# Two attentions of a decoder block regrouped: four self heads on array quarters, two cross heads on row halves

**Profile.** One profiled execution on the slowest core, in us unless ns is written; L12 is line 12 of the kernel. 1 busy time (PEld: TensorE's weight loads), 2 busy tenths in 40 slices (PEclk: granted clock), 3 DMA queues, 4 the chain that ended last, 5 costly groups with the idle time before them and its releaser, 6 DMA issues.

```text
span 4086.4 us, 141198 instructions
## 1 busy us (share of the span) xinstructions
PE 3755.1 (92%) x51008; PEld 3043.0 (74%) x51008; DVE 3133.3 (77%) x4905; ACT 3230.8 (79%) x8954; POOL 2555.4 (63%) x3259
## 2 busy tenths in 40 slices
PE   5999699996899999999899999999989999899995
PEld 5888688885677777777777777777777777677774
DVE  6999544444788878888888887888888888888883
ACT  4888577774788888888788888888888888888883
POOL 3333332223777777777777777777777777777772
PEclk9999899998999999999999999999999999999998
DMA  2000000000121111211112111121111211111111
GB/s 84 0 0 0 5 0 0 0 0 21 25 53 39 38 33 44 55 36 39 32 42 55 35 36 37 39 58 33 38 40 37 54 38 36 42 32 39 39 34 43
DMA packets 128661, 134.17 MB, mean 33 GB/s; under 512 B 72001, under 2 KB 81474, under 8 KB 127170
## 3 DMA queue, kind: packets, MB, share of 16 engines
q1 hardware_dynamic: 128066, 126.27, 12.8%
HBM read 23.46 MB, written 2.10 MB: 6 GB/s over the span
## 4 chain that ended last, share of the span: by engine, by line
PE 56%; issue 14%; DVE 8%; ACT 7%; POOL 7%; SPq 4%; DMA 3%; ACTq 0%; DVEq 0%; POOLq 0%
PE bank L1403 6%; PE bank L1670 6%; PE bank L1654 5%; PE bank L1631 5%; PE bank L1405 5%; PE bank L1404 5%; PE bank L1681 4%; PE bank L1472 4%; PE bank L1450 3%; DVE tu L1214 3%; ACT P L916 2%; PE bank L1484 2%; SPq L461 2%; POOL rsb L594 2%; PE bank L1510 2%
## 5 line engine op out<-in xcount | busy, mean ns | idle before, releaser
L594 POOL TENSOR_TENSOR rsb<-tu 128x512 f32<-128x512 f32 x768 | 1009.8, 1318 | 191.2 <-DVE tu L1214 129.2
L1214 DVE TENSOR_TENSOR tu<-bank,tabs 128x1024 f32<-128x1024 f32 x768 | 917.9, 1220 | 170.4 <-ACT sq L880 63.5
L916 ACT ACTIVATE P<-bank,nb,rn 128x64 f32<-128x64 f32 x3072 | 959.9, 455 | 7.5 <-POOL nb L616 7.5
L556 POOL TENSOR_TENSOR P<-P,ri 128x512 f32<-128x512 f32 x256 | 266.1, 1039 | 590.1 <-DVE ri L1121 590.1
L1403 PE MATMUL bank<-W_high,yTh 128*128 128x512 f32 x1152 | 535.4, 465 | 57.5 <-DVE tu L1214 30.3
L632 POOL TENSOR_TENSOR P<-P,ri 128x1024 f32<-128x1024 f32 x192 | 367.4, 1913 | 296.7 <-DVE ri L1249 293.9
L1631 PE MATMUL bank<-ident,rsb 128*128 128x128 f32 x3072 | 455.4, 279 | 10.0 <-ACT KT L898 5.7
L1405 PE MATMUL bank<-W_high,yTl 128*128 128x512 f32 x1152 | 459.0, 398 | 5.8 <-issue 5.7
L1404 PE MATMUL bank<-W_low,yTh 128*128 128x512 f32 x1152 | 457.9, 397 | 0.0
L1631 PEld LDWEIGHTS bank<-ident,rsb 128*128 128x128 f32 x3072 | 350.4, 141 | 110.8 <-issue 54.9
L625 POOL TENSOR_TENSOR rsb<-rsb,rn 128x512 f32<-128x512 f32 x384 | 400.8, 1049 | 6.3 <-issue 2.4
(11 more groups left out here) (138 smaller groups left out, 8544.4 us busy)
## 6 DMA issues: line engine op xcount, KB each, us to landing
QP<-PTs SPq DMA_DIRECT2D x672, 64.0 KB, 2.0
V<-PTs SPq DMA_DIRECT2D x672, 64.0 KB, 2.0
W<-attn_w_dram SPq DMA_DIRECT2D x5, 1536.0 KB, 7.0
xs<-XB SPq DMA_DIRECT2D x48, 128.0 KB
xs<-XB SPq DMA_DIRECT2D x48, 127.0 KB
W<-attn_w_dram SPq DMA_DIRECT2D x5, 512.0 KB, 4.1
F<-up_w_dram SPq DMA_DIRECT2D x6, 384.0 KB, 7.4
XA<-x_dram SPq DMA_DIRECT2D x4, 512.0 KB, 6.1
```

The costliest lines, as they stand in the source:

```text
L594: pool.tensor_tensor(r, t[:, 0], t[:, 1, :, ::-1, :], ALU.add).then_inc(C.rsum.sem, 1)
L916: e = act.activation(pv[:, h], SPS[r][:, c * 2 * WIN:(c + 1) * 2 * WIN].rearrange("t (b k) -> t b k", b=2), ACT.Exp, bias=nb[:, r * 8 + c: ...
L1214: dve.tensor_tensor(t, ps, tb, ALU.mult).then_inc(C.rotated.sem, 1)
```

**Old kernel.**

- time, median of 3: 4078.18 us
- profiled execution: its time, its span: 4088.25 us, 4086.4 us
- granted TensorE clock, mean: 0.983
- PE busy: 3755.1 us (92%)
- DVE busy: 3133.3 us (77%)
- ACT busy: 3230.8 us (79%)
- POOL busy: 2555.4 us (63%)

**Reference program.**

```python
x = x + self_attn(layernorm(x), Wq, Wk, Wv, Wo, bo)    # 16 heads of 8, causal
x = x + cross_attn(layernorm(x), ctx, Wq, Wk, Wv, Wo)  # 16 heads of 64, no mask
x = x + six_layers(layernorm(x), ...)

def self_attn(x):
    Q, K, V = heads(x @ Wq), heads(x @ Wk), heads(x @ Wv)
    s = einsum('bhqd,bhkd->bhqk', Q, K) / sqrt(8)
    w = softmax(where(causal, -1e6, s))
    return einsum('bhqk,bhkd->bhqd', w, V).reshape(b, s, 128) @ Wo + bo
```

**Modification.** In self-attention the weights of Q and K are laid out so that each head's 8 columns start a block of 32. Projected Q and K then hold four heads in the four row quarters; slot `c*4+b` is row quarter `b` of chunk `c`. The scores of all 16 heads go to four banks, one for each row quarter. DVE subtracts the row maximum into a tile of its own, ACT takes the exponential in two passes of 1024 elements, and DVE sums them. V is repeated 4 times instead of 16 and weighed into four column quarters, and the output projection uses 32x32 tiles of the array. In cross-attention the zeros in Q go, each pair of heads uses the two row halves of the array into two banks, the bias comes straight from a negated maximum, the copy of the output moves from ACT to DVE, and the turns are reordered with smaller lags.

```diff
+                def rowmax(w, b):
+                    n = w.n
+                    dve.wait_ge(C.scores.sem, C.scores.of(n, 1))
+                    dve.tensor_reduce(mx[:, b * 4:(b + 1) * 4], SQUAD[b][:, :].rearrange("t (c k) -> t c k", c=4), AX.X,
+                                      ALU.max, negate=True).then_inc(C.rowmax.sem, 1)
+                def below(w, b):
...
+                    dve.tensor_tensor(PS[p].rearrange("t (c b k) -> t c b k", c=4, b=4)[:, :, b],
+                                      SQUAD[b][:, :].rearrange("t (c k) -> t c k", c=4),
+                                      mx[:, b * 4:(b + 1) * 4].unsqueeze(2).to_broadcast([T, 4, T]),
+                                      ALU.add).then_inc(C.below.sem, 1)
+                def total(w, h):
...
+                    dve.wait_ge(C.prob.sem, C.prob.of(n, h + 1))
+                    dve.tensor_reduce(rs[:, h * 8:(h + 1) * 8],
+                                      PS[p][:, h * 2 * BANK:(h + 1) * 2 * BANK].rearrange("t (s k) -> t s k", k=T),
+                                      AX.X, ALU.add).then_inc(C.total.sem, 1)
+                def gather(w):
...
+                    dve.tensor_reduce(OT[:, 0:T].rearrange("f (s x) -> f x s", s=4),
+                                      OS[p].rearrange("f (x s r) -> f x s r", s=4, r=4), AX.X, ALU.add)
...
+                def turn_self(t):      # DVE
+                    t.run(below, 1, 3)
+                    t.run(gather, 3)
+                    t.run(total, 1, 0)
+                    t.run(recip, 1, 0)
+                    t.run(total, 1, 1)
+                    t.run(rowmax, 0, 0)
+                    t.run(rowmax, 0, 1)
+                    t.run(update, 3)
+                    t.run(recip, 1, 1)
+                    t.run(below, 0, 0)
+                    t.run(below, 0, 1)
+                    t.run(rowmax, 0, 2)
+                    t.run(rowmax, 0, 3)
+                    t.run(below, 0, 2)
+                def exps(w, h):        # ACT, self
...
+                    act.wait_ge(C.below.sem, C.below.of(n, 4))
+                    pv = PS[p][:, h * 2 * BANK:(h + 1) * 2 * BANK]
+                    act.activation(pv, pv, ACT.Exp, scale=float(DH_SELF ** -0.5)).then_inc(C.prob.sem, 1)
+                def scores(w):         # PE, self
...
+                    for c in range(4):
+                        for b in range(4):
+                            row = slice(32 * b, 32 * (b + 1))
+                            mm = pe.matmul(SQUAD[b][:, c * T:(c + 1) * T], QTS[p][row, c * T:(c + 1) * T],
+                                           KTS[p][row, c * T:(c + 1) * T], start=False, stop=c == 3)
+                def weigh_v(w, c):
...
+                    for b in range(4):
+                        v0, k = (4 * c + b) * 32, (c % 2) * BANK + b * T
+                        mm = pe.matmul(PROJ[1][32 * b:32 * (b + 1), c * T:(c + 1) * T], VS[p][:, v0:v0 + 32],
+                                       PTs[:, k:k + T], start=True, stop=True)
+                def project_out(w):
...
+                    pe.matmul(YSELF, ones[:, :], BO[:, :], start=True, stop=False)
+                    for r in range(4):
+                        for b in range(4):
+                            row = slice(32 * b, 32 * (b + 1))
+                            mm = pe.matmul(YSELF[row, :], OT[row, r * 32:(r + 1) * 32],
+                                           SW[row, WO_SELF_AT + r * D:WO_SELF_AT + (r + 1) * D],
+                                           start=False, stop=r == 3)
-                def scores(w, g):      # PE, cross (and self) before
...
-                        mm = pe.matmul(bank[:, i * T:(i + 1) * T], QP[:, (p * H + h) * T:(p * H + h + 1) * T],
-                                       KT[:, (p * 8 + c) * T:(p * 8 + c + 1) * T],
-                                       start=not masked, stop=(not masked or i == GH - 1))
+                def scores(w, j):      # PE, cross
...
+                    pe.wait_ge(C.prob.sem, C.prob.of(n, 2) if j else C.prob.before(n, NG))
                     for i in range(GH):
+                        a = p * 8 * T + (4 * j + i) * T
+                        for r in range(2):
+                            half = slice(64 * r, 64 * (r + 1))
+                            mm = pe.matmul(SPS[r][:, i * T:(i + 1) * T], QP[half, a:a + T], KT[half, a:a + T],
+                                           start=True, stop=True)
+                    mm.then_inc(C.scores.sem, 2)
-                pool.memset(QP[:, :], 0.0).then_inc(qp_zero, 1)
```

More of the change, by code:

```diff
@@ L54 @@
 ATTN_COLS = WO_AT + (INNER // 128) * D
+OUT_LAG = 3
+WV_AT = 2 * BANK
+WO_SELF_AT = WV_AT + D
+SELF_COLS = WO_SELF_AT + BANK
 B1_AT = 3 * D
@@ L158, in build @@
         XTP = YPS[:, 0:T]
-        RESULT = {"self": YPS[:, 0:D], "cross": OTP[:, 0:D]}
+        YSELF, YCROSS = PROJ[0][:, 0:D], YPS[:, 0:D]
+        OS = [sq[:, p * BANK:(p + 1) * BANK] for p in range(2)]
+        SQUAD = [YPS, SPS[0], SPS[1], OTP]
+        SW = tu[:, 0:SELF_COLS]
+        QTS = [QP[:, p * BANK:(p + 1) * BANK] for p in range(2)]
+        KTS = [KT[:, p * BANK:(p + 1) * BANK] for p in range(2)]
+        VS = [V[:, p * BANK:(p + 1) * BANK] for p in range(2)]
+        PS = [P[:, :], QP[:, H * T:2 * H * T]]
+        PTX = [PTs[:, :], tu[:, 0:2 * BANK]]
         YLOC = OTP[:, 0:D]
@@ new lines, in build, with __init__, c @@
+        class CrossCounters:
+            def __init__(self):
+                def c(what, per_unit=1):
+                    return Counter(sem(f"cross_{what}"), per_unit)
+                self.xT_ps, self.proj_ps, self.scores = c("xT_ps"), c("proj_ps", QKV_CHUNKS), c("scores", NG)
+                self.probT_ps, self.av_ps, self.y_ps = c("probT_ps", NG), c("av_ps", 2), c("y_ps")
+                self.tensor = [self.xT_ps, self.proj_ps, self.scores, self.probT_ps, self.av_ps, self.y_ps]
+                self.yT_sb, self.qk_sb, self.v_sb, self.prob = c("yT_sb"), c("qk_sb", 4), c("v_sb", 2), c("prob", NG)
+                self.scalar = [self.yT_sb, self.qk_sb, self.v_sb, self.prob]
+                self.negmax, self.recip, self.probT = c("negmax", NG), c("recip", NG), c("probT", NG)
+                self.oT_sb, self.updated = c("oT_sb", 2), c("updated")
+                self.vector = [self.negmax, self.recip, self.probT, self.oT_sb, self.updated]
@@ L260, in spread_of @@
                 return 16 * SCATTERS * ((n + CREDIT) // 2 + 1)
-        CS, CC, CL = Counters("self"), Counters("cross"), LocalCounters()
+        CS, CC, CL = SelfCounters(), CrossCounters(), LocalCounters()
         def give_credit(eng, counted):
@@ L534, in norm_pass, with self_attention @@
                     pool.tensor_tensor(rstd[:, a], rstd[:, a], powc[:, a], ALU.pow).then_inc(ln_rstd, 1)
-            def attention(C, kind, base, src, after):
+            def self_attention(after):
+                C = CS
                 pool.wait_ge(pass_done, after)
-                if kind == "cross":
-                    pool.memset(QP[:, :], 0.0).then_inc(qp_zero, 1)
-                    pool.wait_ge(ctx_sem, 16)
                 def stage(w):
@@ L546, in stage, with normalise, pick, cross_attention @@
                     hold(pool)
[L547 to L550, removed]
+                    pool.tensor_copy(xa[:, 0:D], cols(XB, u * D, D)).then_inc(C.staged.sem, 1)
+                def normalise(w, h):
+                    n, p = w.n, w.p
+                    pool.wait_ge(C.recip.sem, C.recip.of(n, h + 1))
+                    pv = PS[p][:, h * 2 * BANK:(h + 1) * 2 * BANK].rearrange("t (s k) -> t s k", k=T)
+                    pool.tensor_tensor(pv, pv, ri[:, h * 8:(h + 1) * 8].unsqueeze(2).to_broadcast([T, 8, T]),
+                                       ALU.mult).then_inc(C.probn.sem, 1)
+                def pick(w):
+                    n, p = w.n, w.p
+                    pool.wait_ge(C.o_sb.sem, C.o_sb.of(n, 1))
+                    s = OS[p].rearrange("f (x r) -> f x r", r=4)
+                    pool.tensor_tensor(s, s, pickmask[:, :].unsqueeze(1).to_broadcast([128, 128, 4]),
+                                       ALU.mult).then_inc(C.picked.sem, 1)
+                def turn_self(t):
+                    t.run(stage, 0)
+                    t.run(normalise, 2, 0)
+                    t.run(pick, 3)
+                    t.run(normalise, 2, 1)
+                pipeline(pool, 0, turn_self, MAX_LAG["self"])
+            def cross_attention(after):
+                C = CC
+                pool.wait_ge(pass_done, after)
+                pool.wait_ge(ctx_sem, 16)
+                def stage(w):
+                    n, u = w.n, w.u
+                    pool.wait_ge(C.xT_ps.sem, C.xT_ps.before(n, 1))
+                    hold(pool)
+                    pool.tensor_copy(xa[:, 0:D], cols(XB, u * D, D))
+                    pool.tensor_copy(xa[:, D:2 * D], cols(CTX, u * D, D)).then_inc(C.staged.sem, 1)
                 def normalise(w, g):
@@ L557, in normalise, with turn_cross @@
```

(224 more changed lines are left out.)

322 lines of the change are left out of this document (99 added, 223 removed).

**After the run.** Run time went down by 2.9%.

| | before | after |
|---|---|---|
| time, median | 4077.03 us (4 runs) | 3956.15 us (4 runs) |
| ratio, 95% interval | | 0.9705, 0.9687 to 0.9724 |
| profiled span | 4086.4 us | 3961.9 us |
| granted TensorE clock, mean | 0.983 | 0.977 |
| self-attention, first transpose to last update | 38.0 to 445.3 = 407.3 us | 38.0 to 367.1 = 329.1 us |

The change made the kernel 121 us faster. In the two profiled executions the span fell by 124.5 us: 78.2 in self-attention, 49.6 in cross-attention, 3.7 in the gaps around it (the zeroing of the query tile is gone), less 7.0 that the layers took more.

The account below looks back on a forecast made before the run. PE was taken to set the pace in both attentions, with DVE almost as full in self-attention. 4078 - 54 (self) - 48 (cross) + small losses at tighter hand-offs gave 3980 us, 8 in 10 between 3930 and 4035.

Parts of the forecast that it names:

- Matmul records at 50 ns instead of 132 in self-attention: Self-attention on PE: scores and weighting, 32 records each a unit, overlap on array quarters and fall from 8.4 to 3.2 us.
- The DVE side of self-attention: Self-attention on DVE: 9.2 us of work a unit, exponentials priced at 1 us; 10.6 us a unit expected, 54 us saved.
- PE's added work: Self-attention on PE: six more full matmuls for q and k, 1.6 us, and output projection in 16 small ones, 1.3 us.
- Cross-attention: Cross-attention on PE: 32 scores records fall from 132 to about 85 ns, 1.5 us a unit, 48 us in all.
- The zeroing of the query tile: Cross-attention's query tile: its zeroing goes too, saving some 3 us.
- Slower through small tiles run one after another, at 4240 us: Strongest way to slower: small tiles in series at full-size price, self PE near 18 us a unit; slower given 0.06.

**Why the prediction was right, and which term was mis-sized.**

The kernel went from 4077.0 to 3956.2 us (ratio 0.9705). The forecast was 3980 us with 3930 to 4035 as its range, 98 us less than 4078; it came out 121 us less. The main cause of the gain is that neighbouring small matmuls run at once on different quarters or halves of the array. The number that shows it: with the same scores matmuls in an order that puts neighbours on the same rows, the kernel took 4063.9 us on a chip where the kernel before took 4085.9 and the changed one by its ratio would take 3965. With the weighting in one column quarter at a time it took 4045.1 us. In the trace of self-attention the step from start to start of 16 heads' scores went from 3.56 to 1.10 us a unit and that of the weighting from 3.57 to 1.47.

- **Matmul records at 50 ns instead of 132 in self-attention.** The forecast took one price for scores and weighting. They measured 37 and 53 ns. From start to start a unit's scores went from 3.56 us, four bursts of eight records as this one of the kernel before, to 1.10 us, a factor of 3.2:

```profile
242.78 1.05 PE L1472 MATMUL bank<-KT,QP 128*128 128x128 f32 x8
243.67 0.60 PE L1484 MATMUL bank<-ident,P 128*128 128x128 f32 x4
```

  Inside a burst the factor is four, as four records start together every 0.112 us. The rest goes at the ends: the second group of four starts 0.10 us later than that, and the matmuls of another shape behind the burst 0.20 instead of 0.11 us after its last record.
- **The DVE side of self-attention, the term that was mis-sized.** The forecast let DVE set the pace after the change: 9.2 us of DVE work a unit and 1 us of waiting for the exponentials, which make 10.2, and another 0.4 us without a stated source, against about 10 us for PE; hence 10.6 us a unit and 54 us saved. That was the wrong engine. Measured were 9.6 us a unit (two units from 199.75 to 218.95 us, by DVE's update), PE busy for 49.1 of 50 us, and 78 us saved. PE waited only 2.0 us between 100 and 300 us. DVE was busy 44.1 of 50 us, 8.5 us a unit, since two passes over 512 elements back to back took 1.20 us from start to start, not 1.36. It waited 14.7 us in 21 units for the exponentials, 0.7 us each, and work and waits together fitted into the 9.6 us that PE needed. When PE was relieved of the four mask matmuls, self-attention lost only 11.7 of about 27 us, and PE's waits, 10.0 us in 200, were then for ACT's copies of the transposed probabilities. So the next limit is close by, but by these waits it is not the DVE chain.
- **From the unit to the stage.** By the unit, 12.3 - 9.6 = 2.7 us, 32 units would save 87 us, and the stage saved 78. The first update came 5.5 us later after the stage's start than before (36.8 against 31.3 us), and in the last 16 us, while the pipeline emptied, the granted clock was 0.52, against 1.00 at the end of the stage before.
- **PE's added work.** Six more full matmuls and an output projection in 16 small ones were charged 1.6 and 1.3 us. A group of four full projections took 0.88 us from start to start, so 1.3 us more in all, and the 16 small output matmuls took about 1.0 us from start to start. PE came to 9.6 us a unit where the forecast had about 10. This step held.
- **Was the lighter DVE enough by itself?** No, but it was needed. With the mask multiplication left out of the old pick step, the kernel before gained 18 us and its PE became full (49.97 of 50 us). The other way round was not run. An estimate from the kernel before: DVE was busy for 46.45 of 50 us, 11.4 us of each 12.3 us unit, so faster matmuls with the old DVE work could have taken off 0.9 us a unit at most, not 2.7.
- **Cross-attention.** Forecast 1.5 us a unit, 48 us; measured 1.73 us a unit (15.74 us between starts of the same burst before, 14.01 after) and 49.6 us for the stage. Scores gave about 1.6 us (3.8 to 2.2 us a unit from start to start), at 73 ns a record instead of the 85 forecast, and the weighting another 0.3 because its bursts doubled to 16 records, which the forecast did not count. Against 32 periods of 1.73 us the stage lost some 6 us where the pipeline fills and drains. PE stayed at 50 of 50 us, as forecast. With only the order of its matmuls swapped the stage took 504.7 us, so 38.9 of the 49.6 hang on the overlap.
- **The zeroing of the query tile** was put at 3 us; the gap between the two attentions fell from 24.4 to 21.0 us, and POOL's busy time in it from 11.6 to 8.1.
- **Slower through small tiles run one after another, at 4240 us.** It did not happen with the order that the kernel has. It is what the two regrouped kernels approach: with one group of matmuls each in series they lost 96 and 76 us of the 121, and both stayed below the kernel before. No run had both in series. The sum behind 4240 is off by its own terms: (18 - 12.3) x 32 is 182 us, which makes 4260. In the same way 22 cross units in 350 us are 15.9 us each, not 15.8; neither changes the forecast.
- **Not foreseen: the layers took 7 us more,** with unchanged code. Windows of the kernel before, then of the kernel after, from the first rotation to the end:

```profile
1022.70:4086.40 3063.70, 2862.76 (x43672) 2255.74 (x43670) 2493.33 (x3360) 2519.97 (x6324) 2223.68 (x2865) 0.99 0.17 40
```

```profile
891.20:3961.90 3070.70, 2874.20 (x43672) 2265.68 (x43670) 2469.91 (x3360) 2527.56 (x6324) 2233.19 (x2865) 0.98 0.17 40
```

The counts of records are the same; the granted clock is 0.98 instead of 0.99. Over the whole kernel it was 0.977 to 0.980 in all four executions after, and 0.982 to 0.985 in seven of the kernel before. Why it was lower is open, and so is whether it explains the 7 us.

The Trainium skill, TensorEngine Tiling (Array Packing), Key Properties, says that different tiles can load weights and multiply in parallel. The swapped loops bear that out: 1.10 against 2.74 us for the same 16 matmuls. The same section of the Trainium skill says that a change of the tiling mode drains the engine. The trace shows a small price where the shape changes: a full-size mask matmul is followed after 0.22 us by another full-size one and after 0.31 us by a 128x32 one. These are the rows of the kernel after:

```profile
203.21 0.38 PE L1536 MATMUL bank<-masks,identb 128*128 128x512 bf16 x1
203.43 1.05 PE L1522 MATMUL bank<-yT,tu 128*128 128x128 f32 x8
204.32 0.38 PE L1536 MATMUL bank<-masks,identb 128*128 128x512 bf16 x1
204.63 0.43 PE L1569 MATMUL bank<-PTs,V 128*32 128x128 f32 x8
```

All 61 such changes between 100 and 300 us took 0.31 us. That the price is that of a drain is not shown.

**What to carry to other kernels.**

Heads that use a quarter or half of the array are cheap only if each matmul lies in another quarter than the one before it; the order of the loops around the scores was worth 96 us here, and a small tile alone nothing. Keep matmuls of one shape together in long bursts: each change of shape cost about 0.1 us more than the next matmul of the same shape, and the cross-attention's weighting fell from 82 to 69 ns a record when its bursts doubled. Price a small matmul by busy time over count, never by its mean duration. When two engines are both near full, relieving one gives only about the difference between them (18 us here), so plan the relief of both in one step and look for the next limit close behind.

**What was not expected of the hardware.**

- A weight block of 32 columns whose neighbours use the same column quarter cost 133 ns a record, the same as a full 128x128 one (132 ns).
- The granted clock fell in a stage where PE was full by its records. With the scores' neighbours on the same rows, this window of self-attention has PE busy for 49.80 of 50 us, at a mean clock of 0.93; the changed kernel had 1.00 there:

```profile
150.00:200.00 50.00, 49.80 (x585) 38.81 (x584) 36.09 (x59) 27.50 (x47) 21.75 (x17) 0.93 0.00 0
```

  The trace's record of the clock has 1.2 GHz for 44 us of that stage in ten short pieces. The stage grew by 63 us; the longer bursts explain 1.64 us x 32 = 52 of it. A unit with the clock at 2.4 GHz throughout took 11.2 or 11.3 us, and one with 2.3 us of it at 1.2 GHz took 12.1, so the lower clock can account for the other 11. What lowered it in this kernel was not tested.
- In the layers, from their first rotation to the end, the clock was at 1.2 GHz for 70 us before the change and 101 us after, and the layers took 3063.7 and 3070.7 us. In the four experiments the pairs were 65 us and 3058.3 (the kernel before without its mask multiplication), 82 and 3068.7 (scores with neighbours on the same rows), 90 and 3073.5 (no causal mask), 99 and 3075.3 (weighting in one column quarter at a time). The two kernels with the old attentions had the least of it. The pieces lie at other places in each run, part of them at the ends of the stage where PE has little to do; what shifts them was not tested.
